# A shared tile for the odd field: layers 1 and 2 put their half-empty last tile together, and its row halves go to separate matmuls

**Trace summary.** How to read it: one execution, slowest core, us unless ns; L and a number is a source line. 1 busy time by engine, 2 the same in 40 slices (tenths; PEclk the granted TensorE clock), 3 DMA queues, 4 the chain that set the end, 5 groups by cost and what they waited for, 6 DMA issues and landing times.

```text
span 2549.0 us, 26634 instructions
## 1 busy us (share of the span) xinstructions
PE 2407.9 (94%) x8848; PEld 1575.7 (62%) x8848; DVE 2324.0 (91%) x1749; ACT 1430.8 (56%) x1689; POOL 2050.8 (80%) x1812
## 2 busy tenths in 40 slices
PE   0499999999999999999999999999999999999998
PEld 0265666666666566666666666666666657566665
DVE  1399999999999999999999999999999999999996
ACT  1155555556565565565555555555656556556554
POOL 7578888888888888888888888888888888866654
PEclk9899999999999999999999999999999999999998
DMA  3888888988988888988988988898898898888771
GB/s 94 203 211 226 205 226 209 221 217 215 225 203 221 213 208 217 221 218 209 224 213 213 227 203 225 210 221 214 218 224 206 226 220 205 215 221 216 205 174 42
DMA packets 120823, 527.95 MB, mean 207 GB/s; under 512 B 21390, under 2 KB 47134, under 8 KB 80289
## 3 DMA queue, kind: packets, MB, share of 16 engines
q1 hardware_dynamic: 100684, 521.08, 80.9%
q0 software_dynamic: 19968, 5.15, 2.6%
q10 hardware_dynamic: 32, 0.01, 0.0%
HBM read 518.29 MB, written 57.68 MB: 226 GB/s over the span
## 4 chain that ended last, share of the span: by engine, by line
PE 51%; DVE 30%; issue 11%; DMA 6%; POOL 2%; SPq 1%; ACT 0%; DVEq 0%; POOLq 0%; ACTq 0%
PE z L675 19%; DVE prod L578 17%; DVE low L594 11%; PE z L691 10%; PE z L685 9%; PE z L684 9%; DMA xs<-copies 4%; DVE pp L586 2%; POOL emb L372 1%; PE side L656 1%; DMA rows_dram<-scratch 1%; PE side L650 1%; PE side L652 1%; PE side L651 1%; DMA x_rot<-rows_dram 1%
## 5 line engine op out<-in xcount | busy, mean ns | idle before, releaser
L385 POOL TENSOR_TENSOR low<-prod,high 128x512 fp32r<-128x512 f32 x1024 | 1298.3, 1291 | 339.5 <-ACT high L509 321.9
L513 ACT ACTIVATE high<-pp 128x1024 fp32r<-128x1024 f32 x512 | 525.5, 1026 | 497.0 <-DVE pp L586 494.1
L509 ACT ACTIVATE high<-prod 128x1024 fp32r<-128x1024 f32 x512 | 541.9, 1058 | 345.0 <-DVE prod L578 335.2
L372 POOL DMA_INDIRECT emb<-in_tbl,ids_sb x624 | 594.8, 953 | 134.8 <-issue 101.8
L594 DVE TENSOR_TENSOR low<-pp,high 128x1024 fp32r<-128x1024 f32 x512 | 623.2, 1217 | 2.2 <-ACT high L513 2.2
L578 DVE TENSOR_TENSOR prod<-xa,y 128x1536 f32<-128x1536 f32 x256 | 447.7, 1749 | 99.3 <-PE z L675 82.3
L684 PE MATMUL z<-high,w1h 128*128 128x512 f32 x1024 | 514.2, 502 | 1.8 <-ACT high L509 1.8
L684 PE MATMUL z<-high,w2h 128*128 128x512 f32 x1024 | 507.0, 495 | 0.0
L578 DVE TENSOR_TENSOR prod<-xs,y 128x1536 f32<-128x1536 f32 x256 | 447.4, 1747 | 8.9 <-DMA xs<-copies 8.8
L675 PE MATMUL z<-prod,w0f 128*128 128x512 f32 x896 | 401.0, 596 | 18.5 <-DVE prod L578 18.5
L685 PE MATMUL z<-high,w1l 128*128 128x512 f32 x1024 | 403.7, 394 | 0.0
(11 more groups left out here) (46 smaller groups left out, 1778.0 us busy)
## 6 DMA issues: line engine op xcount, KB each, us to landing
xa<-copies SPq DMA_DIRECT2D x128, 1280.0 KB, 16.8
xs<-copies SPq DMA_DIRECT2D x128, 1280.0 KB, 10.8
x_rot<-rows_dram SPq DMA_DIRECT2D x63, 1638.0 KB
copies<-scratch SPq DMA_DIRECT2D x128, 320.0 KB
x_rep<-rows_dram SPq DMA_DIRECT2D x63, 234.0 KB
emb<-in_tbl,ids_sb POOLq DMA_INDIRECT x624
rows_dram<-scratch SPq DMA_DIRECT2D x16, 480.0 KB, 22.3
scratch<-x_t SPq DMA_DIRECT2D x16, 256.0 KB, 8.4
```

What stands on the lines that cost most here:

```text
L372: nc.gpsimd.indirect_dma_start(emb[:, n % 2, f * D:(f + 1) * D], None, tables[f], bass.IndirectOffsetOnAxis(ids_sb[:, n % 2, f:f + 1], 0)) ...
L385: ins = nc.gpsimd.tensor_tensor(low[:, k % RING_L, i], prod[:, k % RING_S, nf + i], high[:, k % RING_H, i].bitcast(FP32), ALU.subtract)
L509: nc.scalar.activation(high[:, k % RING_H, 0:np_], prod[:, k % RING_S, nf:nf + np_], ACT.Copy).then_inc(high_p, 1)
L513: nc.scalar.activation(high[:, k % RING_H, np_:np_ + nd], pp[:, 0:nd], ACT.Copy).then_inc(high_d, 1)
```

**Timings so far.**

| what | value |
|---|---|
| time, median of 3 runs | 2546.31 us (2544.57 to 2547.71) |
| the profiled execution: time, span | 2550.8 us, 2549.0 us |
| TensorE, VectorE, ScalarE, GpSimd busy | 94%, 91%, 56%, 80% |
| TensorE's granted clock, mean | 0.992 |
| chain that ended last, by engine | TensorE 51%, VectorE 30%, issue 11%, DMA 6% |
| VectorE multiply, 128x1024 and 128x1536 | 1,229 and 1,749 ns |
| VectorE low part, 128x1024 | 1,217 ns |
| ScalarE copy, 128x512 (x) and 128x1024 (high) | 602 and 1,058 ns |
| VectorE's waits for layer 0's matmuls (L675) | 82.3 us in 63 waits |
| TensorE's fp32r matmuls, start to start in a row | 0.23 us |

**Task.**

```python
x0 = xk = e                                     # [B, 39, 16]
for idx, (W, b) in enumerate(params):           # three layers of 128
    z = jnp.einsum('bhd,bkd,hks->bsd', x0, xk, W) + b[None, :, None]
    z = jax.nn.relu(z)
    if idx != n_layers - 1:
        half = z.shape[1] // 2
        xk = z[:, :half, :]
        direct.append(z[:, half:, :])
    else:
        direct.append(z)
logit = jnp.sum(jnp.concatenate(direct, axis=1), axis=-1)
```

**Change tried.** The twentieth tile leaves both layers' own chunks. Layer 2 of column s-1 puts its odd field's product into rows 0 to 63 of a shared tile, and layer 1 of column s into rows 64 to 127. The shared tile is a third "d" tile of layer 2's last step (`shares`): one multiply of x_odd by y_odd on VectorE, then a high and a low part with the step's own d tile, and three pairs of matmuls that each read 64 rows and write two different PSUM banks. Layer 2's last chunk has one full, two p and one d tile of its own; layer 1's last has no full tile, three p and one d. ScalarE writes each layer's hidden rows once more, into half of y_odd (`read_odd`); two transfers of 64 rows load x_odd. GpSimd's low parts of a chunk are one instruction instead of one for each tile.

```diff
+ODD = T12 - 1
-CHUNKS += [(2, 5 * c, 1, 2, 2) for c in range(4)]
-CHUNKS += [(1, 5 * c, 1, 2, 2) for c in range(4)]
+CHUNKS += [(2, 0, 1, 2, 2), (2, 5, 1, 2, 2), (2, 10, 1, 2, 2), (2, 15, 1, 2, 1)]
+CHUNKS += [(1, 0, 1, 2, 2), (1, 5, 1, 2, 2), (1, 10, 1, 2, 2), (1, 15, 0, 3, 1)]
...
+def shares(t):
+
+    return t % STEPS == LAST[2]
...
+            def load_odd(s):
+
+                if s > 0:
+                    sp.wait_ge(mult_d, d_chunks((s - 1) * STEPS + LAST[2]))
+                for a, g in enumerate((s - 1, s)):
+                    if 0 <= g < SLOTS:
+                        rows = copies[g // 4, g % 4, 0:COPIES, ODD * C:(ODD + 1) * C].unsqueeze(1)
+                        sp.dma_start(x_odd[a * HALF:(a + 1) * HALF], rows.to_broadcast([COPIES, HALF // COPIES, C])
+                                     ).then_inc(odd_in, 16)
...
-                for i in range(np_):
-                    ins = nc.gpsimd.tensor_tensor(low[:, k % RING_L, i], prod[:, k % RING_S, nf + i],
-                                                  high[:, k % RING_H, i].bitcast(FP32), ALU.subtract)
-                ins.then_inc(low_p, 1)
+                nc.gpsimd.tensor_tensor(low[:, k % RING_L, 0:np_], prod[:, k % RING_S, nf:nf + np_],
+                                        high[:, k % RING_H, 0:np_].bitcast(FP32), ALU.subtract).then_inc(low_p, 1)
...
+            def read_odd(layer, g):
...
+                to = y_odd[HALF:S] if layer == 0 else y_odd[0:HALF]
+                nc.scalar.activation(to, bank[rows], ACT.Relu, bias=bias[rows, layer:layer + 1]).then_inc(odd_read, 1)
...
+                if nd:
+                    a, b = operands(t, nf + np_, nd)
+                    ins = nc.vector.tensor_tensor(pp[:, 0:nd], a, b, ALU.mult)
+                if shares(t):
+                    s = t // STEPS
+                    dve.wait_ge(odd_in, 16 + 32 * s - 16 * (s == SLOTS))
+                    dve.wait_ge(odd_read, 2 * s + (s < SLOTS))
+                    ins = nc.vector.tensor_tensor(pp[:, nd], x_odd[:], y_odd[:], ALU.mult)
+                ins.then_inc(mult_d, 1)
...
+                s = t // STEPS
+                if shares(t):
+                    pe.wait_ge(high_d, d_chunks(t))
+                    next_bank = z[instance(1, s) % 2][:] if s < SLOTS else None
...
+                    lower, upper = high[0:HALF, k % RING_H, np_ + nd], high[HALF:S, k % RING_H, np_ + nd]
+                    for w in (wh, wl):
+                        if s > 0:
+                            nc.tensor.matmul(bank, w[2][0:HALF, SPLIT[2].index(ODD)], lower, start=False, stop=False)
+                        if s < SLOTS:
+                            nc.tensor.matmul(next_bank, w[1][HALF:S, SPLIT[1].index(ODD)], upper, start=w is wh, stop=False)
...
+                if shares(t):
+                    pe.wait_ge(low_d, d_chunks(t))
+                    lower, upper = low[0:HALF, k % RING_L, np_ + nd], low[HALF:S, k % RING_L, np_ + nd]
+                    if s > 0:
+                        ins = nc.tensor.matmul(bank, wh[2][0:HALF, SPLIT[2].index(ODD)], lower, start=False, stop=True)
+                    if s < SLOTS:
+                        ins = nc.tensor.matmul(next_bank, wh[1][HALF:S, SPLIT[1].index(ODD)], upper, start=False, stop=False)
                 ins.then_inc(contracted, 1)
```

More of the change, by code:

```diff
@@ L53, with parts @@
          for n in range(3)}
+for _n in (1, 2):
+    SPLIT[_n].append(ODD)
 FULL = {n: [first + i for layer, first, nf, np_, nd in sorted(CHUNKS) if layer == n for i in range(nf)]
         for n in range(3)}
+def shares(t):
+    return t % STEPS == LAST[2]
 def has_chunk(t):
     late = CHUNKS[t % STEPS][0] == 2
-    return 0 <= t and late <= t // STEPS < SLOTS + late
+    return 0 <= t and (late and not shares(t)) <= t // STEPS < SLOTS + late
+def parts(t):
+    layer, first, nf, np_, nd = CHUNKS[t % STEPS]
+    return (layer, first, nf, np_, nd) if t >= STEPS or layer != 2 else (layer, first, 0, 0, 0)
 def column(t):
@@ L76 @@
 chunks = counted(has_chunk)
-d_chunks = counted(lambda t: has_chunk(t) and CHUNKS[t % STEPS][4])
-p_chunks = counted(lambda t: has_chunk(t) and CHUNKS[t % STEPS][3])
+s_chunks = counted(lambda t: has_chunk(t) and sum(parts(t)[2:4]))
+d_chunks = counted(lambda t: has_chunk(t) and parts(t)[4] + shares(t))
+p_chunks = counted(lambda t: has_chunk(t) and parts(t)[3])
 def layer_at(t, steps):
@@ L97, in instance @@
     t = (g + (layer == 2)) * STEPS + LAST[layer]
-    return sum(has_chunk(s) for s in range(t + 1) if s % STEPS in LAST.values()) - 1
+    return sum(has_chunk(s) and column(s) >= 0 for s in range(t + 1) if s % STEPS in LAST.values()) - 1
 def x_steps(n):
@@ L154, in build @@
         xa = sb("xa", [128, 2, 10, C])
-        xs = sb("xs", [128, 10, C])
+        xs = sb("xs", [128, ODD - 10, C])
+        x_odd = sb("x_odd", [128, C])
+        y_odd = sb("y_odd", [128, C])
         x_rot = sb("x_rot", [128, T0, C])
@@ L172, in build @@
         total = {n: sb(f"total{n}", [128, C]) for n in ("01", "2")}
-        half_sum = sb("half_sum", [128, 256])
         logits = {n: sb(f"logits{n}", [128, 128]) for n in ("01", "2")}
@@ L220, in build @@
         xs_in = [sem(f"xs_in{c}") for c in range(2)]
+        odd_in = sem("odd_in")
         x0_ready = sem("x0_ready")
@@ L230, in build @@
         hidden = {n: sem(f"hidden{n}") for n in (1, 2)}
+        odd_read = sem("odd_read")
         layer_read = sem("layer_read")
@@ L241, in x_tiles @@
         def x_tiles(g, c):
-            return xs[:, 5 * c - 10:5 * c - 5] if c > 1 else xa[:, g % 2, 5 * c:5 * c + 5]
+            return xs[:, 5 * c - 10:min(5 * c + 5, ODD) - 10] if c > 1 else xa[:, g % 2, 5 * c:5 * c + 5]
         @block.sync
@@ L289, in load_rot @@
             def load_rot(g):
-                sp.wait_ge(mult_s, chunks((g - 1) * STEPS + LAST[0]))
+                sp.wait_ge(mult_s, s_chunks((g - 1) * STEPS + LAST[0]))
                 rows = rows_dram[g // 4, g % 4]
@@ L300, in load_x @@
                     t = (before + 1) * STEPS + FIRST[2] + c
-                    sp.wait_ge(mult_s, chunks(t))
+                    sp.wait_ge(mult_s, s_chunks(t))
                     if CHUNKS[t % STEPS][4]:
@@ L305, in load_x @@
                     sp.wait_ge(copies_out[g % 4], (g // 4 + 1) * 16 * 2)
-                rows = copies[g // 4, g % 4, :, 5 * c * C:5 * (c + 1) * C]
-                sp.dma_start(x_tiles(g, c), rows.unsqueeze(1).to_broadcast([2 * COPIES, HALF // COPIES, 5 * C])
+                rows = copies[g // 4, g % 4, :, 5 * c * C:min(5 * c + 5, ODD) * C].unsqueeze(1)
+                sp.dma_start(x_tiles(g, c), rows.to_broadcast([2 * COPIES, HALF // COPIES, rows.shape[-1]])
                              ).then_inc(xs_in[c - 2] if c > 1 else xa_in[g % 2][c], 16)
+            def load_odd(s):
[6 more added lines that the diff above has]
+                                     ).then_inc(odd_in, 16)
             def load_ids(n):
@@ L338, in _ @@
             copy_rows(0, 0)
-            for c in range(4):
+            load_x(0, 0)
+            load_odd(0)
+            for c in range(1, 4):
                 load_x(0, c)
@@ L361, in _ @@
                     load_x(g + 1, 1)
+                load_odd(g + 1)
                 if g + 2 < SLOTS:
@@ L376, in low_part @@
             def low_part(t):
-                _, _, _, np_, _ = CHUNKS[t % STEPS]
+                _, _, nf, np_, _ = parts(t)
                 pool.wait_ge(high_p, p_chunks(t))
@@ L382, in low_part @@
                 k = chunks(t) - 1
-                nf = CHUNKS[t % STEPS][2]
-                for i in range(np_):
-                    ins = nc.gpsimd.tensor_tensor(low[:, k % RING_L, i], prod[:, k % RING_S, nf + i],
-                                                  high[:, k % RING_H, i].bitcast(FP32), ALU.subtract)
-                ins.then_inc(low_p, 1)
+                nc.gpsimd.tensor_tensor(low[:, k % RING_L, 0:np_], prod[:, k % RING_S, nf:nf + np_],
+                                        high[:, k % RING_H, 0:np_].bitcast(FP32), ALU.subtract).then_inc(low_p, 1)
             def add_up(name, g):
@@ L398, in add_up @@
                     pool.wait_ge(added[name], 3 * n + 3)
-                    nc.gpsimd.tensor_tensor(half_sum[:], total[name][:, 0:256], total[name][:, 256:512],
+                    half_sum = direct[name]
+                    nc.gpsimd.tensor_tensor(half_sum[:, 0:256], total[name][:, 0:256], total[name][:, 256:512],
                                             ALU.add).then_inc(halved, 1)
@@ L421, in _ @@
                         pool.wait_ge(side_ready, side_count("x", n - 2, 1))
-                if has_chunk(t) and CHUNKS[t % STEPS][3]:
+                if has_chunk(t) and parts(t)[3]:
                     low_part(t)
@@ L469, in read_hidden @@
                     last = (g - 1 + (k == 2)) * STEPS + LAST[k]
-                    act.wait_ge(mult_s, chunks(last))
+                    act.wait_ge(mult_s, s_chunks(last))
                     if CHUNKS[last % STEPS][4]:
@@ L476, in read_hidden @@
```

(86 more changed lines are left out.)

**Outcome.** Slower: a run takes 7.3% more time than it did.

The kernel after the change takes 2732.38 us (2730.52 to 2732.94, median of four runs) beside 2547.01 us for the kernel before: 1.0726 times as long, 95% interval 1.0708 to 1.0745. The profiled execution spans 2728.7 us, 179.7 us more than before's 2549.0.

What follows compares the result with a forecast made beforehand. VectorE was taken to work without a gap except where it waits for TensorE before layer 2's first product. Delays of 0.73 and 0.13 us a column, 0.86 x 63 = 54 us in all, led to 2597 us, range 2568 to 2613.

Steps and rivals of the forecast that it cites:

- The shared tile's separate multiply adds 0.13 us: On VectorE, multiplying the shared tile in an instruction of its own adds 0.13 us a column.
- VectorE's microsecond saved a column is worth nothing, as the seam waits for TensorE: Layer 1's last chunk: VectorE is spared about 1 us a column, but already waits 1.22 us for TensorE there.
- the seam: Path from layer 1's last chunk through layer 0's start on TensorE and a free product buffer to layer 2 on VectorE.
- GpSimd's third tile delays layer 0 by 0.89 us, and by about 0.25 us in columns with top-network matmuls: Layer 1's last chunk: three tiles for GpSimd instead of two start layer 0 later, 0.73 us on average.
- the way in which it would not have ended slower: GpSimd does three joined tiles in the 2.5 us two took; layer 0 begins near 1301.9, time 2544 us.
- The half-row matmuls matter little: On TensorE, whether the half-row matmuls overlap matters little, as TensorE has slack around them; no size given.

**Why the prediction was wrong.**

The main cause of the loss is that VectorE's multiply of the shared tile, which alone takes 0.69 us, stood still until GpSimd's low part had finished: 2,863 ns in the mean, 186.1 us in 65 of them. With its second operand taken from PSUM (half of its rows are then another layer's, with the same work for every engine) it needed 44.8 us in all, and the kernel 2590.87 us instead of 2732.38. With both operands left in SBUF, and GpSimd's low part put behind the multiply instead, it needed 45.1 us and the kernel 2591.75 us. Either way the two no longer collide, and some 141 us go, of the 185 us that the change cost.

- *The shared tile's separate multiply adds 0.13 us.* This is the step that failed. The 0.13 us came without a working, and are no more than the fixed cost of one more instruction (1,229 and 1,749 ns for 1,024 and 1,536 columns would give 0.19), known only from multiplies of which one operand lies in PSUM. As a fixed cost it was about right: without the collision two multiplies of 0.70 and 0.69 us stand where one of 1.23 stood. But the new one reads x_odd and y_odd, both in SBUF, while GpSimd reads SBUF beside it, and the prediction put nothing for that. It cost 2.86 - 0.69 = 2.17 us a column more than that price. The change allocates y_odd in SBUF; in its loop over the columns the kernel before had no VectorE multiply with two SBUF operands, and that should have been said as a risk with a price: the rest of GpSimd's 2.4 us.
- *VectorE's microsecond saved a column is worth nothing, as the seam waits for TensorE.* Right in size: with the collision taken away VectorE's busy time was 2265.6 us, 58.4 less than before, but its waits for TensorE were 194.2 us, 107.2 more. The place was another than forecast: the wait before layer 2's first multiply hardly grew (82.3 to 88.4 us), and the rest came before layer 0's last multiply (4.7 to 105.8 us), which needs the buffer of layer 1's last chunk.
- *GpSimd's third tile delays layer 0 by 0.89 us, and by about 0.25 us in columns with top-network matmuls.* Right: layer 0 began 8.46 us after the chunk's multiply, where it had begun after 7.57, and in the columns with top-network matmuls after 8.53 in place of 8.22. GpSimd's three tiles took 3.49 us, where 3.53 were forecast, and ScalarE's copy 1.47, where 1.48 were (602 and 1,058 ns would give 1.50); the way in which it would not have ended slower, three tiles in 2.5 us, did not come about. With the chunk back at two tiles for GpSimd, and the multiply from PSUM, the kernel took 2520.71 us, 70.2 us less than with three.
- *The half-row matmuls matter little.* Nothing speaks against it: with GpSimd put behind the multiply the kernel has all of them, and its 2591.75 us are explained without them.

The forecast of 2597 us (the terms, 54 us on 2546, give 2600) is close to the kernel without the collision, which took 2591 to 2592 us; the 141 us of the collision were not in it, and the range ended at 2613.

The Trainium skill, SBUF — State Buffer, section "Who interferes with whom", says that a VectorE instruction with two SBUF inputs contends with a GpSimd instruction that reads SBUF, and that one with at most one SBUF input, outside the two-port modes, does not. The traces agree with both: 2,863 ns beside GpSimd's low part with both operands in SBUF, 689 ns beside it with one in PSUM.

**What to carry to other kernels.**

Ask of every new operand where it lies, not only how many columns it has: a VectorE multiply that read one operand from PSUM ran beside GpSimd in 0.69 us here, and with both in SBUF it waited for the end of GpSimd's low part, which reads SBUF too. Such a wait stands in no bracket; it shows as one form with a mean four times that of its twin, whose ends follow another engine's ends. And work taken from an engine that already waits at a seam is worth what the seam allows: moving one tile to GpSimd at that seam cost 70 us, more than the shared tile saved. With that move undone and no collision the kernel took 2520.71 us, some 34 less than the kernel before, which ran beside it in 2554.30.

**What the runs showed that was not expected.**

The multiply that began first was not served first. In the second column of the kernel after, it began at 2059.54, during GpSimd's lookup, which ended at 2060.10; GpSimd's low part began at 2060.12 and ran in full, and the multiply ended 0.58 us behind it, after 3.53 us. So the low part went ahead of it, although the multiply's record starts 0.58 us earlier. The lookup was not what held it: with GpSimd's low part put behind the multiply, fourteen multiplies began about as far into a lookup and took 0.69 to 0.70 us. One of them:

```profile
1338.90 0.96 POOL L405 DMA_INDIRECT emb<-in_tbl,ids_sb  x1 [0.16 <-issue]
1339.31 0.69 DVE L640 TENSOR_TENSOR pp<-x_odd,y_odd 128x512 f32<-128x512 f32 x1
```

Why the low part came first stays open. The Trainium skill, SBUF — State Buffer, section "SBUF: two separate sides", gives the shared pair of ports to whichever instruction starts first, for its whole length. The whole length agrees; the order does not for this multiply, by the starts that the records have.

The half-row matmuls do overlap, and gain nothing. TensorE's timeline of the kernel after, in the step with the shared tile:

```profile
1330.62 0.40 PE L743 MATMUL z<-high,w2l 128*128 128x512 f32 x1
1330.95 0.50 PE L754 MATMUL z<-high,w2h 64*128 64x512 f32 x1
1330.95 0.50 PE L756 MATMUL z<-high,w1h 64*128 64x512 f32 x1
1331.29 0.39 PE L754 MATMUL z<-high,w2l 64*128 64x512 f32 x1
1331.29 0.39 PE L756 MATMUL z<-high,w1l 64*128 64x512 f32 x1
1331.61 0.97 PE L762 MATMUL z<-low,w2h 128*128 128x512 f32 x3
1332.51 0.49 PE L768 MATMUL z<-low,w2h 64*128 64x512 f32 x1
1332.51 0.49 PE L770 MATMUL z<-low,w1h 64*128 64x512 f32 x1
1332.93 0.70 PE L734 MATMUL z<-prod,w1f 128*128 128x512 f32 x1
```

Both matmuls of a pair start together. From 1330.62 to 1331.61 there are one full matmul and two pairs, from there to 1332.93 three full ones and one pair: 2.31 us in all (2.30 to 2.33 in 48 of the 63 columns, and under 2.30 in none). Less four full ones at 0.23 us, the three pairs took 1.39 us, as long as six full matmuls in a row would (6 x 0.23 = 1.38). Wider spacing around the pairs takes back what the overlap gives: the first pair starts 0.33 us after the full matmul ahead of it, where full ones in a row are 0.23 us apart. The Trainium skill, TensorEngine Tiling (Array Packing), section "Key Properties", says that changing the tiling mode drains the engine; these spacings agree with it. No run here tells the drain from other causes of them.
